# A graph and expert kernel: projections of two stages rewritten, the switch stage rearranged, filler chunks left out

### What is the reference?

```python
x = x + GCN(layernorm(x))      # h = layernorm(x) @ W_conv; segment sums over 100000 edges + self loops; (h + b_conv) @ W_lin + b_lin
x = x + switch(layernorm(x))   # logits -> argmax over 32 experts -> one expert of 256x64x256 per node
x = x + GAT2(layernorm(x))     # two layers: softmax over each node's edges, relu(out / denominator + bias), next projection
x = x + mixture(layernorm(x))  # router scores by a third edge pass over 131072 edges, top 2 of 4 dense experts
```

### What does the change do?

- `project_gcn` replaces the first projection. The rows of x are loaded once for all 49 tiles into `g.tokens`, which stays allocated through the first gather pass and the switch stage. ScalarE normalises; VectorE takes the projected rows out of PSUM.
- The helper that runs beside the first gather pass makes the bias row `b_lin + b_conv @ W_lin` and adds it to x on VectorE, one group at chunk 38, 42, ... 62.
- The switch stage has no load of x, no bias set-up and no bias add. ScalarE normalises, sums use four PSUM banks, and the argmax is two reductions over a group in place of one maximum and one index search per tile.
- `project_second` replaces the second gat projection: the denominators go into a column by node through a transposition, 128 by 49 reciprocals are taken, and the division is the scale of the copy out of PSUM; the bias is multiplied by the denominator before it.
- A pass goes through 831 chunks (1073 in the router pass), not 832 and 1088. The expert units of the last batch are spread over its 17 chunks.

The diff, cut to its core:

```diff
+USED1, USED2 = (E1 + NPAD + P - 1) // P, (E2 + NPAD + P - 1) // P
...
 class SecondGraph:
+        self.bias_at = {38 + 4 * gi: gi for gi in range(NG)}
...
     def vector(self, dve, c):
+        if c == 1:
+            dve.wait_ge(self.bias_in, 3 * 16)
+            dve.tensor_scalar(self.b_wide[:, :], self.g.ones[:, :], self.b_conv[:, 0:1], None, ALU.mult).then_inc(self.bias_made, 1)
+        if c == 3:
+            dve.wait_ge(self.bias_made, 2)
+            dve.tensor_tensor(self.b_lin[:, :], self.b_lin[:, :], self.g.bank[4][:, 0:D], ALU.add).then_inc(self.bias_made, 1)
+            dve.wait_ge(self.bias_made, 3)
+        if c in self.bias_at:
+            gi = self.bias_at[c]
+            rows = self.g.tokens[:, gi * G:(gi + 1) * G, :]
+            dve.tensor_tensor(rows, rows, self.b_lin[:, :].unsqueeze(1).broadcast_to([P, G, D]), ALU.add)
...
 def gather_pass(...):
+    used = USED1 if c0 == 0 else USED2
+    in_last = used - (nb - 1) * B
...
-                    unit_at[b * B + k * B // n] = len(unit_at)
+                    unit_at[b * B + k * (in_last if b == nb - 1 else B) // n] = len(unit_at)
...
-                for c in range(n_chunks):
+                for c in range(used):
...
-                    for j in range(B):
+                    for j in range(in_batch(b)):
...
+def project_gcn(nc, io, g):
...
+                for gi in range(NG):
+                    sp.dma_start(x[:, gi * G:(gi + 1) * G, :], x_rows[:, gi * G:(gi + 1) * G, :]).then_inc(x_in[gi], 16)
...
+                def normal(gi):
+                    dve.wait_ge(x_in[gi], 16)
+                    for t in range(G):
+                        dve.bn_stats(parts[:, t, :], x[:, gi * G + t, :])
...
+                def rows(gi):
+                    dve.wait_ge(made, gi + 1)
+                    if gi >= 2:
+                        dve.wait_ge(stored[gi % 2], 16 * (gi // 2))
+                    for k, (a, b) in enumerate(HALVES):
+                        last = dve.tensor_tensor(trow[:, gi % 2, a:b, :], g.bank[4 + gi % 2 * 2 + k][:, 0:(b - a) * HID].rearrange("p (t d) -> p t d", d=HID),
+                                                 g.dinv[:, gi * G + a:gi * G + b].unsqueeze(2).broadcast_to([P, b - a, HID]), ALU.mult)
...
+                def normed(gi):
+                    act.wait_ge(scale_ready, gi + 1)
...
+                    for t in range(G):
+                        last = act.activation(xn[:, t, :], x[:, gi * G + t, :], ACT.Identity, bias=shift[:, t:t + 1], scale=inv[:, t:t + 1])
...
+def project_second(nc, io, g):
...
+                    for c in (0, 1):
+                        dve.scalar_tensor_tensor(out=xt[:, gi % 2, c, :], in0=g.acc[:, 2, nodes], scalar=bias[:, c:c + 1], in1=g.acc[:, c, nodes],
+                                                 op0=ALU.mult, op1=ALU.add).then_inc(summed, 1)
...
+                dve.reciprocal(inv_den[:, :], g.bank[7][:, 0:NT]).then_inc(inverted, 1)
...
+                        act.activation(xt[:, gi % 2, c, :], xt[:, gi % 2, c, :], ACT.Relu).then_inc(xt_ready, 1)
...
+                        act.activation(trow[:, gi % 2, t, 0:OUT], g.bank[(gi * G + t) % 7][:, 0:OUT], ACT.Copy, scale=inv_den[:, gi * G + t:gi * G + t + 1]).then_inc(taken, 1)
...
 def switch_experts(nc, io, g):
-                for gi in range(NG):
-                    sp.dma_start(x[:, gi * G:(gi + 1) * G, :], rows[:, gi * G:(gi + 1) * G, :]).then_inc(x_in[gi], 16)
...
-                    pool.tensor_tensor(v, v, blin_all[:, :].unsqueeze(1).broadcast_to([P, G, D]), ALU.add).then_inc(shifted, 1)
...
-                    norm.vector(dve, x[:, gi * G:(gi + 1) * G, :], xn[:, gi * G:(gi + 1) * G, :], gi, xn_ready)
...
-                    for t in range(G):
-                        dve.max(out=top[:, t, :], in_=logits[:, t, :])
-                    dve.drain()
-                    for t in range(G):
-                        dve.max_index(out=topi[:, t, :], in_max=top[:, t, :], in_values=logits[:, t, :])
...
+                    dve.tensor_reduce(top[:, :], logits[:, :, :], AX, ALU.max)
+                    dve.drain()
+                    dve.tensor_tensor(same[:, :, :], logits[:, :, :], top[:, :].unsqueeze(2).broadcast_to([P, G, EXPERTS]), ALU.is_equal)
+                    dve.drain()
+                    dve.tensor_tensor(same[:, :, :], same[:, :, :], ranks, ALU.mult)
+                    dve.drain()
+                    dve.tensor_reduce(best[:, :], same[:, :, :], AX, ALU.max)
...
+                    for t in range(G):
+                        last = act.activation(xn[:, gi * G + t, :], x[:, gi * G + t, :], ACT.Identity, bias=shift[:, t:t + 1], scale=inv[:, t:t + 1])
...
 def gnn_ffn(nc, *args):
-        project(nc, io, g, "gcn")
-        gather_pass(nc, io, g, "gcn", io["table_gcn"], 0, C1, lambda m: SecondGraph(...))
         with ExitStack() as tokens:
             g.tokens = Memory(nc, tokens, "tokens").sbuf("x", [P, NT, D])
+            project_gcn(nc, io, g)
+            gather_pass(nc, io, g, "gcn", io["table_gcn"], 0, C1, lambda m: SecondGraph(...))
             switch_experts(nc, io, g)
...
-            project(nc, io, g, "gat1")
+            project_second(nc, io, g)
```

More of the change, by code:

```diff
@@ L662, in tensor @@
         n = len(self.sorter.plan)
+        if c == 2:
+            pe.wait_ge(self.bias_made, 1)
+            self.nc.tensor.matmul(self.g.bank[4][:, 0:D], self.b_wide[:, :], self.w_lin[:, :], start=True, stop=True).then_inc(self.bias_made, 1)
         for i in self.at.get(c, ()):
@@ L1336, in turned_copies, with _, rooted @@
     last.then_inc(done, 1)
+def project_gcn(nc, io, g):
+    with ExitStack() as stack:
+        m = Memory(nc, stack, "project_gcn")
+        x = g.tokens
+        xn, xt = m.sbuf("xn", [P, G, D]), m.sbuf("xt", [P, 2, G, 2, P])
+        wt, trow = m.sbuf("wt", [P, 2, HID]), m.sbuf("trow", [P, 2, G, HID])
+        parts, mv = m.sbuf("parts", [P, G, 6]), m.sbuf("mv", [P, G, 2])
+        var, root, inv, tmp, shift = (m.sbuf(k, [P, G]) for k in ("var", "root", "inv", "tmp", "shift"))
+        w_in, x_in, stored = m.sem("w_in"), [m.sem(f"x_in{i}") for i in range(NG)], [m.sem(f"stored{i}") for i in (0, 1)]
+        var_ready, root_ready, scale_ready = m.sem("var_ready"), m.sem("root_ready"), m.sem("scale_ready")
+        xn_ready, turned, copied = m.sem("xn_ready"), m.sem("turned"), m.sem("copied")
+        made, taken = m.sem("made"), m.sem("taken")
+        HALVES = ((0, 4), (4, G))
+        with nc.Block() as block:
+            @block.sync
+            def _(sp):
+                x_rows = io["x"].rearrange("(t p) d -> p t d", p=P)
+                table = io["table_gcn"].rearrange("(t p) w -> p t w", p=P)
+                for gi in range(NG):
+                    sp.dma_start(x[:, gi * G:(gi + 1) * G, :], x_rows[:, gi * G:(gi + 1) * G, :]).then_inc(x_in[gi], 16)
+                    if gi == 0:
+                        sp.dma_start(wt[:, :, :], io["W_conv"].rearrange("(c p) n -> p c n", p=P)).then_inc(w_in, 16)
+                for gi in range(NG):
+                    sp.wait_ge(taken, gi + 1)
+                    sp.dma_start(table[:, gi * G:(gi + 1) * G, :], trow[:, gi % 2]).then_inc(stored[gi % 2], 16)
+                for i in (0, 1):
+                    sp.wait_ge(stored[i], 16 * len(range(i, NG, 2)))
+            @block.vector
+            def _(dve):
+                def normal(gi):
[4 more added lines that the diff above has]
+                    for t in range(G):
+                        dve.bn_aggr(mv[:, t, :], parts[:, t, :])
+                    dve.drain()
+                    dve.tensor_scalar(var[:, :], mv[:, :, 1], EPS, None, ALU.add).then_inc(var_ready, 1)
+                    dve.drain()
+                    dve.wait_ge(root_ready, gi + 1)
+                    if gi:
+                        dve.wait_ge(xn_ready, gi)
+                    newton(dve, var[:, :], root[:, :], inv[:, :], tmp[:, :])
+                    dve.scalar_tensor_tensor(out=shift[:, :], in0=mv[:, :, 0], scalar=-1.0, in1=inv[:, :], op0=ALU.mult, op1=ALU.mult).then_inc(scale_ready, 1)
+                def rows(gi):
[5 more added lines that the diff above has]
+                                                 g.dinv[:, gi * G + a:gi * G + b].unsqueeze(2).broadcast_to([P, b - a, HID]), ALU.mult)
+                    last.then_inc(taken, 1)
+                for gi in range(NG):
+                    normal(gi)
+                    if gi:
+                        rows(gi - 1)
+                rows(NG - 1)
+            @block.tensor
+            def _(pe):
+                for gi in range(NG):
+                    pe.wait_ge(xn_ready, gi + 1)
+                    for q in range(4):
+                        if gi:
+                            pe.wait_ge(copied, gi * 4 - 4 + q + 1)
+                        for i in range(4 * q, min(4 * q + 4, 2 * G)):
+                            t, c = divmod(i, 2)
```

(181 more changed lines are left out.)

80 lines of the change are left out of this document (36 added, 44 removed).

### What did one profiled run look like?

The page is one execution under the profiler, slowest core; times in us unless marked ns, Lnnn a source line. Parts: engine busy times, 40 slices in busy tenths (PEclk is TensorE's granted clock), DMA queues, the critical chain, the costliest instruction groups (busy, mean ns, idle before and its releaser), DMA issues. The chain is left out here.

```text
span 5981.5 us, 89275 instructions
## 1 busy us (share of the span) xinstructions
PE 3717.4 (62%) x20817; PEld 3108.3 (52%) x20883; DVE 3158.3 (53%) x11820; ACT 2373.5 (40%) x8685; POOL 3728.8 (62%) x3910
## 2 busy tenths in 40 slices
PE   6643344434536377777764777777647777777772
PEld 3333333334435266667653676666645555555552
DVE  9845555557724344444453444444545555555557
ACT  7523232322113144444442444444424444444440
POOL 3017777777245477777734777777367777777750
PEclk9966665555668688888786888888768888888885
DMA  2022222222235334443423343443331111112215
GB/s 79 4 79 52 52 52 52 52 52 54 77 104 166 112 107 107 107 108 107 107 56 103 107 108 107 107 108 107 102 85 32 35 35 35 34 34 36 35 28 219
DMA packets 286879, 469.99 MB, mean 79 GB/s; under 512 B 75239, under 2 KB 210168, under 8 KB 284834
## 3 DMA queue, kind: packets, MB, share of 16 engines
q0 software_dynamic: 146016, 302.49, 20.8%
q1 hardware_dynamic: 140355, 161.89, 8.3%
HBM read 373.37 MB, written 90.72 MB: 78 GB/s over the span
## 5 line engine op out<-in xcount | busy, mean ns | idle before, releaser
L888 POOL DMA_INDIRECT gat_rows<-table_gat,g_src_of x1664 | 1579.9, 949 | 707.1 <-issue 480.1
L1261 ACT ACTIVATE g_acc<-bank 128x381 f32 (+2 forms) x3584 | 1337.8, 373 | 67.2 <-issue 5.8
L1189 PE MATMUL bank<-gat_onehot,gat_rows 128*128 128x128 f32 x6656 | 1224.3, 313 | 189.9 <-DVE gat_onehot L1069 149.4
L888 POOL DMA_INDIRECT router_rows<-table_router,g_src_of x1088 | 1060.8, 975 | 350.8 <-issue 322.5
L1189 PEld LDWEIGHTS bank<-gat_onehot,gat_rows 128*128 128x128 f32 x6656 | 1013.9, 218 | 274.3 <-DVE gat_onehot L1069 205.7
L888 POOL DMA_INDIRECT gcn_rows<-table_gcn,g_src_of x832 | 822.2, 988 | 253.4 <-issue 253.1
L1189 PE MATMUL bank<-gcn_onehot,gcn_rows 128*128 128x128 f32 x1664 | 403.0, 430 | 649.3 <-DMA gcn_rows<-table_gcn,g_src_of 606.1
L1189 PEld LDWEIGHTS bank<-gcn_onehot,gcn_rows 128*128 128x128 f32 x1664 | 361.3, 325 | 691.2 <-DMA gcn_rows<-table_gcn,g_src_of 634.5
L1191 PE MATMUL bank<-gat_onehot,g_ones 128*128 128x128 f32 x3328 | 717.1, 301 | 0.0
L1259 ACT ACTIVATE gat_first_col<-bank 128x3 f32<-128x3 f32 x1664 | 283.9, 171 | 1071.6 <-PE bank L1191 839.3
L1069 DVE TENSOR_SCALAR gat_onehot<-g_iota,gat_rel_now,gat_wcol 128x128 f32<-128x128 f32 x1664 | 581.3, 354 | 6.4 <-issue 1.2
(11 more groups left out here) (453 smaller groups left out, 5236.4 us busy)
## 6 DMA issues: line engine op xcount, KB each, us to landing
gat_rows<-table_gat,g_src_of POOLq DMA_INDIRECT x1664
expert_out<-g_acc SPq DMA_DIRECT2D x100, 256.0 KB
router_rows<-table_router,g_src_of POOLq DMA_INDIRECT x1088
mix_outs<-expert_out SPq DMA_DIRECT2D x4, 3584.0 KB
gcn_rows<-table_gcn,g_src_of POOLq DMA_INDIRECT x832
table_gat<-project_gat_trow SPq DMA_DIRECT2D x14, 910.0 KB, 4.4
tokens_in<-sort_blank SPq DMA_DIRECT2D x10, 1024.0 KB
g_acc<-tokens_in SPq DMA_DIRECT2D x40, 256.0 KB, 2.7
```

The lines of the kernel that those rows point to most:

```text
L888: pool.indirect_dma_start(rows[:, slot // B, slot % B, :], None, row_ap, bass.IndirectOffsetOnAxis(g.src[:, at:at + 1], 0)).then_inc(gathe ...
L1189: last = nc.tensor.matmul(out[:, k * P:(k + 1) * P], rows[:, b % RING, j, k * P:(k + 1) * P], onehot[:, j % SLOTS, :], start=True, stop=True)
L1261: act.activation(acc[0:ROWS, 0:blocks, bass.ds(at + 1, P - 1)], src[:, :, 1:P], ACT.Copy).then_inc(moved, 1)
```

### What were the times without the change?

| | |
|---|---|
| median of 3 runs (lowest to highest) | 5991.14 us (5985.83 to 5995.34) |
| profiled execution | 5983.54 us, span 5981.5 us |
| mean granted TensorE clock | 0.769 |
| TensorE matmul busy | 3717.4 us (62%) |
| VectorE busy | 3158.3 us (53%) |
| ScalarE busy | 2373.5 us (40%) |
| GpSimd busy | 3728.8 us (62%) |

### What was predicted before the run?

Five places in series on one core, so each stage's gain reaches the end, with TensorE near the bound in the switch stage and GpSimd's gathers in the passes: 36 + 48 + 26 + 34 - 2 = 142 us, so 5849 us, between 5815 and 5885.

### What happened to the run time?

The edit saved 1.3% of the run time.

The changed kernel took 5908.69 us (median of 4 runs, 5906.16 to 5912.63), the kernel before 5988.49 us (5983.7 to 5995.34): a ratio of 0.987, with a 95% interval of 0.9859 to 0.9882. The forecast was 5849 us between 5815 and 5885. The direction was right, but the gain was 80 us instead of about 140, or 1.3% where 2.4% had been forecast.

The account below looks back on a forecast made before the run.

Parts of the forecast that it names:

- Second gat projection: Second gat projection: 86 us falls to about 60 as reciprocals over 128 copies become one small one; TensorE's 50.2 us stays; -26.
- Chunks left out: Gather passes: one chunk fewer in each of three node passes, -4, and fifteen in the router pass; together -34 us.
- The term of 11 us for the work behind the last gather: Router pass: the 52 us behind its last gather shrink less than in proportion, same expert units in fewer chunks; -11.
- Switch stage: Switch stage: 170 us falls to about 122, close to TensorE's 84.3 us plus a start and the counting behind it; -48.
- First projection: First projection: 106 us falls to about 70 as one chain per group becomes three overlapping engines; -36.
- Bias adds beside the gathers: First gather pass: seven VectorE bias adds of 2.0 us, mostly hidden as GpSimd's 1.29 us per chunk bounds it; +2.
- The forecast's own way to a slower end: First gather pass: adds and longer-lived x slow 832 chunks from 1.29 to 1.50 us, costing 175 us: 6024 us; slower 0.02.

### Why was the prediction right in its direction and too large?

The kernel became faster because three stages between the gather passes became shorter: the second gat projection by 33 us, the routing of the switch stage by 24 and the first projection by 20, against 70.6 us in all between the two profiled executions; the passes as a whole gave nothing. With the second gat projection of before put back alone, the kernel took 5937.7 us instead of 5908.7.

The forecast's terms add up to 142 us. Of the 71 us that the traces fall short of it, about 29 lie in the chunks left out, 24 in the switch stage, 16 in the first projection and 4 in the bias adds; the second gat projection gave 7 more than forecast. The other 5 or so lie in stages that the change left alone.

- *Second gat projection, 26 us expected.* Right, a little small. The 40 us of reciprocals went, VectorE's work fell from 60.0 to 17.5 us, and TensorE became the bound: its projection matmuls run without a gap for 45.9 of the 58 us. The set-up shrank too: TensorE's idle time ahead of these matmuls fell from 20.9 to 12.2 us.
- *Chunks left out, 34 us expected, about 5 measured.* This is the step that failed most. The forecast read GpSimd's unbroken row of gathers as the bound of the router pass and let the end move with it. The gathers did end 19.5 us earlier, but their consumers go at almost the same pace (in the kernel before 41.1 us per batch of 32 chunks where they waited for no gather, against 41.0 us for the gathers), and the last batch's scores, which are taken at chunk 17 of the batch before, began 1393.4 us after the first gather instead of 1393.8. So the pass and what follows it became only 1.6 us shorter. The term of 11 us for the work behind the last gather was mis-sized too: the last batch took 20.1 us instead of 24.5, a gain of 4.4, as TensorE is busy in 19.0 of them with the same eight expert units in fewer chunks. With the filler put back alone the kernel took 5913.7 us, 5 us more than the changed one; with the matmuls of those eight units left out the last batch took 13.5 us and the kernel 5896.5 us, with runs up to 5911.5.
- *Switch stage, 48 us expected, 24.4 measured.* The removal of the front part (load, bias set-up and bias add) was right: 30.8 us from the last gather to the second group's sums. The step that failed was that the stage would go down to near TensorE's busy time once VectorE had less to do. The new code queues the square root of the next group on ScalarE before the last copies of this one, which ties two groups into a loop: a group took 16.8 us, where it had taken 15.1 to 15.6 with 3 us more of VectorE work. With that one instruction moved behind the copies the kernel took 5887.0 us, 21.7 less, and four of the seven groups 11 to 12 us. The 24.4 us and the 19.7 us that this order gained in the stage make 44, close to the 48.
- *First projection, 36 us expected, 20.2 measured.* The forecast let three engines overlap with nothing to tie them. The same step failed in the same way: the next group's square root stood ahead of this group's copies and made a loop of 10.7 us per group. With the root moved behind the copies a group took 7.6 to 8.7 us and the kernel 5893.5 us, 15.2 less, of which the trace shows 11.2 in this stage; 20.2 + 11.2 = 31.
- *Bias adds beside the gathers, 2 us of cost expected.* Mis-sized. They were hidden on VectorE but not for GpSimd: each stretched one gather from 0.94 to 1.73 us, 5.5 us for seven, and the pass took 5.0 us more with one chunk less. The forecast's own way to a slower end, gathers disturbed by the adds, thus came about in small, for seven gathers and not for all 832. No run took the adds out, so the 5.5 us are read from the time line alone.

The Trainium skill, page "SBUF — State Buffer", section "Who interferes with whom", says that a VectorE instruction with two inputs in SBUF contends with a GpSimd instruction that reads SBUF, as its second input comes through the read interface that the two share. The trace agrees as far as it goes: the add reads two SBUF operands and the gather reads its indices there, and the gather that starts beside it takes 0.79 us longer.

The Trainium skill, page "TensorE: Matmul & The Clock Gate", section "Loop structure matters more than you think", says that the loop nest decides whether the matmuls stay warm, that is at the high clock. The traces agree where the loop was: with the same instructions in another order the granted clock of the first projection was 0.91 instead of 0.76, and that of the four shortened routing groups together 0.80 instead of 0.70. Over the whole routing it was 0.67 instead of 0.69.

What stays open: the two orders were not tried together, and what sets the pace of the consumers in the router pass was not tried. The stretch from the scatter of tokens to the first gat pass, the router projection and the mixing, whose code the change left alone, took 2 to 3 us longer after it. Over the five variants of the changed kernel the first took 336.1 to 341.4 us (336.1 before the change, 338.8 after it) and the second 165.5 to 169.2 us (167.4 and 170.3), so differences of this size come without a change of code there; their cause was not looked for.

### What carries over to other kernels?

An engine that issues without a break is a bound only if what consumes its work has time to spare: compare the pace of both, and look at which wait ends last, before a shorter queue is booked as a gain. When work moves from one engine to another in a software pipeline, write down the order in each queue and follow the waits round once; an instruction for the next group that is queued ahead of the last ones of this group can close a loop that costs more than the moved work. A stage's length goes to its busiest engine only if no such loop is left.

### What did the runs show of the hardware?

A VectorE add of 128x1792 f32 values, 2.02 us, stretched the indirect DMA that GpSimd began beside it from 0.94 to 1.73 us. In the kernel before the other side is seen: while GpSimd added rows (3.96 us each), VectorE operations on seven elements per partition took 3.35 to 3.84 us, where they take 0.17 us alone.

```profile
1533.84 3.35 DVE L1312 SCALAR_TENSOR_TENSOR switch_ln_tmp<-switch_ln_inv 128x7 f32<-128x7 f32 x1
1537.26 3.84 DVE L1314 SCALAR_TENSOR_TENSOR switch_ln_tmp<-switch_ln_tmp,switch_ln_var 128x7 f32<-128x7 f32 x1
```

The prediction had the first only as a far chance, for every gather, and the second not at all. The first gave the adds a price on GpSimd although VectorE had room for them, and the second is a part of what the removed GpSimd adds gave back: the statistics of the first group alone stood for 11 us in three such operations.
